# Gated expert rows added by scatter to residual rows in memory, and a query bias taken out of the matmul loop

## The diff under test

A buffer that holds residual rows, and a bias that is added after the sum.

Each sequence of x is stored to memory after the first attention, in place of the zeros. The sum of the exponentials that the gate needs travels with each token's row through the dispatch (a row is 258 words wide, and an empty slot carries 1.0). VectorE takes the gate from the loaded slots, multiplies b2 by it, and makes gate * product + gate * b2 out of each expert's product; the indirect DMA then adds these rows to the residual rows (`compute_op=ALU.add`). After the last expert the rows are loaded straight into x, and the step that multiplied and added them on VectorE is gone. The one-row matmul leaves the loop of the query spectrum: VectorE multiplies bq by the zero-frequency row of the key spectrum once, sums it by head, and PE adds it to the correlation with one more matmul of one row. The two loops over experts on SyncE and VectorE are unrolled.

```diff
 FK = F // P
 CAP = B * TQ // E
 SLOTS = E * CAP
-ROW = D + 1
+ROW = D + 2
 NOBODY = 2 * B * TQ
 I = 704
 IK = (I + P - 1) // P
...
         (_, wtT, wf, of, oT) = carve(wbuf, [(4096,), (DK, P), (4, P), (2, DK, D), (2, DK, TQ)])
         (xh, prod, qs) = carve(wbuf, [(2, DK, TQ), (2, 4, D), (2, 2, D)])
+        dckw, = carve(wbuf[0:1, 4864:], [(B, D)])
         (corr, wts) = carve(wbuf, [(TQ,), (TOPK, TQ)])
         (u1, u2) = carve(wbuf, [(2, 2, D), (2, 2, D)])
...
                 eng.wait_ge(pKF, n - 1)
             eng.tensor_tensor(kv[:, n % 2].rearrange("p (b d) -> p b d", b=2), ps[0:TC, bank, :].rearrange("p (b d) -> p b d", b=2),
                               bkv[:, None, j * D:(j + 1) * D].broadcast_to([TC, 2, D]), ALU.add).then_inc(eKV[j], 1)
+        def gate_step(n, step):
+            return 2 * n + 2 * max(n - 2, 0) + step
         def spectrum(r, j, m=slice(0, 2)):
...
                 sp.dma_start(w1[:, e], a["w1"][e]).then_inc(ldw1[e], 16)
                 sp.dma_start(w2[:, e], a["w2"][e]).then_inc(ldw2[e], 16)
                 sp.dma_start(b2[:, e], a["b2"][e].partition_broadcast(P)).then_inc(ldb2[e], 16)
-            for e in range(B * TQ // (P * 4)):
-                sp.dma_start(ytok.rearrange("(e p t) d -> e p t d", p=P, t=4)[e], zeros[:, :, 0:D]).then_inc(yzeroed, 16)
             sp.wait_ge(wtail, 1)
             load_gu(sp, 0)
             sp.dma_start(w1a[:], a["w1a"]).then_inc(ld["w1a"], 16)
...
             sp.dma_start(idft[:], a["idft"]).then_inc(ld["idft"], 16)
             sp.dma_start(corrm[:], a["corrm"]).then_inc(ld["corrm"], 16)
             sp.dma_start(wdft[:], a["wdft"]).then_inc(ld["wdft"], 16)
-            for dst, src in ((bkv[:], a["bkv"].partition_broadcast(TC)), (bq[:], a["bq"]), (bo[:], a["bo"].partition_broadcast(P)), (dcrow[:], a["dcrow"])):
+            for dst, src in ((bkv[:], a["bkv"].partition_broadcast(TC)), (bq[:, 0:D], a["bq"]), (bq[:, D:2 * D], a["bq"]), (bo[:], a["bo"].partition_broadcast(P))):
                 sp.dma_start(dst, src).then_inc(ld["bias"], 16)
+            rows = xres.rearrange("(b t p) d -> b p t d", t=2, p=P)
+            for n in range(B):
+                sp.wait_ge(x1s.sem, x1s.at(Round(0, n, B)))
+                sp.dma_start(rows[n], x[:, 2 * n:2 * n + 2, :]).then_inc(xst, 16)
             for u in range(2):
                 for t in range(2):
                     sp.wait_ge(scat[u][t], 16 * (B // 2))
...
                 if nx.valid:
                     sp.wait_ge(pD.sem, pD.at(r))
                     sp.wait_ge(idk, r.n + 1)
+                    sp.wait_ge(gt, gate_step(r.n, 1))
                     load_dsp(nx)
                     sp.wait_ge(pG1.sem, pG1.at(r))
                     sp.dma_start(w1[:, r.parity], a["w1"][nx.n]).then_inc(ldw1[r.parity], 16)
...
             load_dsp(Round(0, 0, E))
             load_dsp(Round(0, 1, E))
-            rounds(sp, body, E, 0, E - 2, 1, (E - 2) // 2)
+            for n in range(E - 1):
+                body(Round(0, n, E))
             for u in range(2):
                 sp.wait_ge(stored[u], 2 * 16 * (E // 2))
-            yv = ytok.rearrange("(b t p) d -> b p t d", t=2, p=P)
             for n in range(B):
-                sp.dma_start(yg[:, 2 * n:2 * n + 2, :], yv[n]).then_inc(gath[n], 16)
+                sp.dma_start(x[:, 2 * n:2 * n + 2, :], rows[n]).then_inc(gath[n], 16)
             ov = out.rearrange("(b t p) d -> b p t d", t=2, p=P)
             def store(r):
...
             keys(Round(0, 1, B))
             scales1(2)
             gp.wait_ge(vpad, 16)
+            gp.memset(zeros[:, :, D + 1], 1.0)
             gp.memset(zerosid, NOBODY).then_inc(idset, 1)
             normalise(first, 0)
             normalise(first, 1)
...
                 gp.wait_ge(idk, r.n + 1)
                 gp.wait_ge(ye.sem, ye.at(r))
                 for t in range(CAP // P):
-                    gp.indirect_dma_start(out=ytok, out_offset=bass.IndirectOffsetOnAxis(ap=eids[:, bass.ds(r.n * 2 + t, 1)], axis=0),
+                    gp.indirect_dma_start(out=xres, out_offset=bass.IndirectOffsetOnAxis(ap=eids[:, bass.ds(r.n * 2 + t, 1)], axis=0),
                                           in_=yex[:, r.parity, t, :], in_offset=None, bounds_check=B * TQ - 1,
-                                          oob_is_err=False).then_inc(stored[r.parity], 16)
+                                          oob_is_err=False, compute_op=ALU.add).then_inc(stored[r.parity], 16)
             keep_ids(Round(0, 0, E))
             keep_ids(Round(0, 1, E))
...
             load_gu(gp, 1)
             gp.wait_ge(wp, 10)
             gp.dma_start(wnd, a["wd"].rearrange("(h p) i -> p h i", p=P)).then_inc(ld["wnat2"], 16)
-            gp.wait_ge(yzeroed, 16 * (B * TQ // (P * 4)))
+            gp.wait_ge(xst, 16 * B)
             for n in range(E):
                 give_back(Round(0, n, E))
...
                 for m in range(2):
                     o = ps[:, 6 + r.parity, m * D:(m + 1) * D]
                     for k in range(DK):
-                        ins = pe.matmul(o, xh[:, r.parity, k, m * P:(m + 1) * P], w1a[:, 0, k], start=(k == 0), stop=(m == 1 and k == 1))
-                    if m == 0:
-                        pe.matmul(o, dcrow[:], bq[:], start=False, stop=True)
+                        ins = mm(o, xh[:, r.parity, k, m * P:(m + 1) * P], w1a[:, 0, k], k, DK)
                 ins.then_inc(pQF.sem, 1)
             def spectra(r):
...
             pe.wait_ge(sp.sem, sp.at(Round(0, B - 1, B)))
             pe.wait_ge(ld["corrm"], 16)
             for j in range(4):
-                ins = mm(ps[:, 3, 0:TQ], pc[:, j].rearrange("p b h -> p (b h)"), corrm[:, j], j, 4)
+                pe.matmul(ps[:, 3, 0:TQ], pc[:, j].rearrange("p b h -> p (b h)"), corrm[:, j], start=(j == 0), stop=False)
+            pe.wait_ge(dcs, 2)
+            ins = pe.matmul(ps[:, 3, 0:TQ], dcq[:].rearrange("p b h -> p (b h)"), corrm[0:1, 0], start=False, stop=True)
             ins.then_inc(pCO.sem, 1)
             kv_freq(4)
             kv_freq(5)
...
                 act.wait_ge(ga.sem, ga.at(r, 4))
                 for t in range(2):
                     act.activation(gexp[:, t], ps[:, 7, t * E:(t + 1) * E], ACT.Exp, bias=ntop[:, t:t + 1],
-                                   accum_out=gsum[:, bass.ds(r.n * 2 + t, 1)]).then_inc(gx.sem, 1)
+                                   accum_out=xn2[:, r.parity, t, D + 1:ROW]).then_inc(gx.sem, 1)
             def body(r):
                 b, p, n, n2, n3, pp = r, r.shift(-1), r.shift(1), r.shift(2), r.shift(3), r.shift(-2)
...
                 body(Round(0, n, B))
-            dv.reciprocal(grec[:], gsum[:]).then_inc(bulk, 1)
-            dv.wait_ge(bulk, 1)
-            dv.tensor_scalar(grec[:], grec[:], gates4[:, 2:3], None, ALU.mult).then_inc(bulk, 1)
-            dv.tensor_scalar(keep[:], pos[:], float(CAP), None, ALU.is_lt).then_inc(bulk, 1)
-            dv.wait_ge(bulk, 3)
-            dv.tensor_tensor(gk[:], grec[:], keep[:], ALU.mult).then_inc(bulk, 1)
-            dv.wait_ge(bulk, 4)
             dv.tensor_scalar(clips[:], clips[:], QMAX, QMAX, ALU.mult, ALU.add).then_inc(sch, 1)
             dv.wait_ge(sch, 1)
             dv.reciprocal(clipr[:], clips[:]).then_inc(sch, 1)
...
                     for h in range(2):
                         dv.tensor_scalar(diag[:, h], ident[:], wsc[:, 2, h:h + 1], None, ALU.mult).then_inc(wp, 1)
+            def row_gates(r):
+                dv.reciprocal(dg[:, r.n], dsp[:, r.parity, :, D + 1]).then_inc(gt, 1)
+                dv.wait_ge(gt, gate_step(r.n, 1))
+                dv.tensor_scalar(dg[:, r.n], dg[:, r.n], gates4[:, 2:3], None, ALU.mult).then_inc(gt, 1)
+            def gated_bias(r):
+                dv.wait_ge(ldb2[r.parity], 16 * (r.half + 1))
+                dv.wait_ge(gt, gate_step(r.n, 2))
+                if r.n:
+                    dv.wait_ge(ye.sem, ye.at(r.shift(-1)))
+                for t in range(2):
+                    dv.tensor_scalar(b2g[:, t], b2[:, r.parity], dg[:, r.n, t:t + 1], None, ALU.mult).then_inc(gt, 1)
             def expert(r):
                 if r.valid:
                     dv.wait_ge(pD.sem, pD.at(r))
                     if r.shift(-2).valid:
                         dv.wait_ge(pG1.sem, pG1.at(r.shift(-2)))
                     dv.tensor_copy(dspT[:, r.parity].rearrange("p k s -> p (k s)"), ps[:, r.parity, :]).then_inc(eD.sem, 1)
+                    row_gates(r)
                 if r.static and 1 <= r.n <= 3:
                     quantise_one(r.n - 1)
                 q = r.shift(-2)
                 if q.valid:
+                    gated_bias(q)
+                    dv.wait_ge(gt, 2 * min(q.n + 3, E) + 2 * (q.n + 1))
                     dv.wait_ge(pG2.sem, pG2.at(q))
-                    dv.wait_ge(ldb2[q.parity], 16 * (q.half + 1))
                     if q.shift(-2).valid:
                         dv.wait_ge(stored[q.parity], 2 * 16 * q.half)
```

(46 more changed lines are left out.)

## What the kernel has to compute

```python
# x: (8, 256, 256); ctx: (8, 77, 256)
x = x + tanh(g_xattn[0]) * attention(layernorm(x), ctx)

h = layernorm(x).reshape(2048, 256)                 # first feed-forward
gates = softmax(h @ wg)                             # (2048, 8)
mask = one_hot(argmax(gates)); loc = cumsum(mask) - 1; mask = mask * (loc < 256)
hid = gelu(dispatched(h, mask) @ w1 + b1)
rows = hid @ w2 + b2                                # (8, 256, 256)
x = x + tanh(g_ffn[0]) * gates_of_choice * rows_back_to_tokens   # dropped tokens get 0

Q = layernorm(x) @ Wq + bq                          # second attention, heads of 16
K = pad(ctx @ Wk + bk); V = pad(ctx @ Wv + bv)
corr = irfft(rfft(Q) * conj(rfft(K))).mean(-1)
w, idx = top_k(corr, 5); w = softmax(w)
x = x + tanh(g_xattn[1]) * (sum_k w_k * roll(V, idx_k) @ Wo + bo)

x = x + tanh(g_ffn[1]) * int8_style_gated_ffn(layernorm(x))
```

## Baseline

| what | value |
|---|---|
| time, median of 3 runs | 458.32 us (457.52 to 458.48) |
| profiled execution, its own time | 458.09 us |
| span of its trace | 456.3 us |
| mean granted TensorE clock | 0.928 |
| PE busy | 406.9 us (89%) |
| VectorE (DVE) busy | 259.3 us (57%) |
| ScalarE (ACT) busy | 208.1 us (46%) |
| GpSimd (POOL) busy | 219.2 us (48%) |
| bytes written to memory | 11.14 MB |

### One profiled run, no edit

The page is one execution under the profiler, slowest core; times in us unless marked ns, Lnnn a source line. Parts: engine busy times, 40 slices in busy tenths (PEclk is TensorE's granted clock), DMA queues, the critical chain, the costliest instruction groups (busy, mean ns, idle before and its releaser), DMA issues.

```text
span 456.3 us, 6587 instructions
## 1 busy us (share of the span) xinstructions
PE 406.9 (89%) x2186; PEld 309.0 (68%) x2188; DVE 259.3 (57%) x504; ACT 208.1 (46%) x390; POOL 219.2 (48%) x356
## 2 busy tenths in 40 slices
PE   7999999999886799999999999899969995687494
PEld 7667778877775388888888885577636884232242
DVE  1577898999923254511101003497595885389785
ACT  3465686767652142221122204554223355786452
POOL 5359577888865410211011111576765663364053
PEclk9999999999998599999999999899988998599559
DMA  8229991000000227655463304200000000000023
GB/s 245 93 83 304 394 379 46 13 24 25 26 23 31 71 82 275 225 166 187 158 230 122 121 24 122 85 1 1 0 0 1 0 0 1 2 1 0 1 69 115
DMA packets 20974, 42.74 MB, mean 94 GB/s; under 512 B 2399, under 2 KB 15762, under 8 KB 18768
## 3 DMA queue, kind: packets, MB, share of 16 engines
q1 hardware_dynamic: 19056, 37.06, 24.3%
q0 software_dynamic: 1888, 5.30, 3.3%
HBM read 31.56 MB, written 11.14 MB: 94 GB/s over the span
## 4 chain that ended last, share of the span: by engine, by line
PE 63%; DVE 11%; issue 10%; POOL 9%; ACT 4%; DMA 1%; ACTq 0%; SPq 0%; POOLq 0%; DVEq 0%
PE ps L730 48%; PE ps L800 5%; PE ps L826 4%; POOL wbuf L665 3%; PE ps L763 2%; POOL rstd L529 2%; POOL wbuf L685 1%; DMA w0b<-in_w 1%; DVE wbuf L1847 1%; DVE hmaxs L1803 1%; DVE wbuf L1708 1%; PE ps L962 1%; DVE wbuf L1845 1%; DVE pool L1496 1%; PE ps L776 1%
## 5 line engine op out<-in xcount | busy, mean ns | idle before, releaser
L1330 ACT ACTIVATE pool<-ps,b 128x256 f32<-128x256 f32 x64 | 26.8, 471 | 70.5 <-PE ps L730 70.4
L730 PE MATMUL ps<-dspT,wbuf 128*128 128x256 f32 x256 | 57.0, 381 | 0.0
L730 PE MATMUL ps<-wbuf,pool 128*128 128x256 f32 x256 | 56.4, 379 | 0.0
L640 POOL DMA_INDIRECT expert_rows_by_token<-pool,eids x16 | 15.7, 982 | 82.1 <-DVE pool L1651 79.7
L1651 DVE TENSOR_TENSOR pool<-ps,b 128x512 f32<-128x512 f32 x8 | 5.5, 691 | 84.3 <-PE ps L730 84.3
L730 PEld LDWEIGHTS ps<-wbuf,pool 128*128 128x128 f32 x256 | 48.6, 190 | 6.6
L730 PEld LDWEIGHTS ps<-dspT,wbuf 128*128 128x128 f32 x256 | 48.4, 191 | 6.7 <-issue 0.3
L553 POOL TENSOR_TENSOR pool<-pool,rden 128x1232 f32<-128x1232 f32 x16 | 36.1, 2257 | 10.7 <-DVE rden L1512 10.7
L1230 ACT ACTIVATE xn<-x,nmr,rstd 128x256 f32<-128x256 f32 (+1 forms) x48 | 26.2, 594 | 24.5 <-POOL nmr L531 23.0
L1212 ACT COPY pool<-ps 104x512 f32<-104x512 f32 x48 | 26.5, 586 | 18.8 <-PE ps L826 18.8
L730 PE MATMUL ps<-w1b,w0b 128*128 128x512 bf16 (+1 forms) x94 | 24.6, 412 | 5.8 <-DVE w1b L1781 3.4
(11 more groups left out here) (228 smaller groups left out, 867.1 us busy)
## 6 DMA issues: line engine op xcount, KB each, us to landing
wbuf<-in_w SPq DMA_DIRECT2D x16, 1024.0 KB, 5.0
dispatched<-pool SPq DMA_DIRECT2D x4, 514.0 KB, 7.5
dsp<-dispatched SPq DMA_DIRECT2D x8, 257.0 KB, 5.6
expert_rows_by_token<-pool SPq DMA_DIRECT2D x4, 512.0 KB, 12.9
pool<-expert_rows_by_token SPq DMA_DIRECT2D x8, 256.0 KB, 5.3
out<-x SPq DMA_DIRECT2D x8, 256.0 KB, 2.2
x<-in_x SPq DMA_DIRECT2D x1, 1280.0 KB, 7.9
w0b<-in_w SPq DMA_DIRECT2D x4, 256.0 KB, 7.1
```

Source lines behind the costliest of these rows:

```text
L640: gp.indirect_dma_start(out=ytok, out_offset=bass.IndirectOffsetOnAxis(ap=eids[:, bass.ds(r.n * 2 + t, 1)], axis=0), in_=yex[:, r.parity, ...
L730: return pe.matmul(o, l, r, start=(k == 0), stop=(k == n - 1))
L1330: act.activation(hid[:, r.parity, f], ps[:, 2 + f // 2, (f % 2) * CAP:(f % 2 + 1) * CAP], ACT.Gelu_apprx_tanh, bias=b1[:, bass.ds(r.n * FK ...
```

## Measured

Change in run time: -0.86%.

The changed kernel takes 453.74 us (median of 20 runs, 452.02 to 457.36) against 458.56 us for the kernel before (20 runs). The ratio is 0.9914 with a 95% interval of 0.9894 to 0.9934, so it is faster by 3.0 to 4.9 us; the two medians lie 4.8 us apart. The 20 times of the changed kernel form two groups, 13 from 452.0 to 455.3 us and 7 from 456.9 to 457.4 us, the latter with a mean granted clock of 0.916 or 0.917 instead of 0.933 to 0.942; the profile is of a run of the first group, and why there is a second is not known.

A forecast was written before the change was run, and what follows sets the result against it. The prediction took PE, GpSimd and VectorE as about equally long in the query loop; 3.8 us gained less 0.6, 0.5 and 0.7 gave 2.0 us, with perhaps some tenths from the gates: 456.0 us, within 453.3 to 459.6.

The forecast's parts named there:

- three costs: Around the query loop: 0.6 us for the product, 0.5 us for the extra matmul, 0.7 us for the adding scatter.
- Three engines about equally long: Query loop behind the expert stage: PE, GpSimd and VectorE about equally long, at 4.29 us a sequence.
- The gain in the loop: Query loop: period falls from 4.29 to about 3.75 us, 0.55 us less, for seven sequences: 3.8 us gained.
- The product of bias and key spectrum: Ahead of the third sequence's statistics: two passes, about 4.8 us, mostly hidden behind PE's first two sequences; 0.6 us charged.
- The adding scatter: End of the expert stage: reading its destination takes 2 us more, about 1.3 us hidden, 0.7 us lost.
- The extra matmul in the correlation: In the correlation: one more matmul costs 0.5 us.
- The gates no longer prepared ahead of the experts: Ahead of the experts: dropping this preparation may add some tenths of a us to the gain.
- The sum: Whole change: 3.8 - 0.6 - 0.5 - 0.7 = 2.0 us gained, perhaps some tenths more from the gates.

## Review

### Why the prediction was right, and where its sizes were off

The forecast was 456.0 us in a range of 453.3 to 459.6, faster with a chance of 0.68. Measured were medians of 453.74 us against 458.56 us, and a ratio of 0.9914, near the lower end. The direction and the mechanism held: a shorter loop, less three costs. The sizes did not: the gain and all three costs were forecast too small, and that the time fell inside the range owes something to luck, since these errors partly cancel and 1.9 of the 5.4 us between the two profiles lie where nothing was forecast.

**Main cause.** In the query loop of the second attention two engines were full at the same pace. PE ran without a gap at 4.28 us a sequence, and VectorE was busy for 3.97 of 4.29 us and for the rest waited only for its own instructions. The change relieves both: PE loses the one-row bias matmul, VectorE the two gated additions. The loop then runs at 3.45 us, PE's sixteen matmul instructions back to back. That both reliefs are needed for the shorter period was measured. With the gated rows alone, and the bias still in the loop, the period stayed at 4.27 us and the time was 459.93 us, 1.0039 times the old one. With the bias alone taken out, PE waited 0.48 to 0.65 us in each of the last four sequences for rows that VectorE delivered every 4.29 us, and the time was 459.1 us, 1.0032 times the old one. Together: 0.9914. Each half also bears its own cost, the adding scatter in the one and the product in the other, so the periods and not the two times are the proof; with the bias alone taken out, PE did gain 2.27 us behind the last statistics, and the product cost more.

**Three engines about equally long.** The prediction said so of PE, VectorE and GpSimd, although the chain of waits named GpSimd alone. For PE and VectorE it is right, as the two halves showed. GpSimd was not a bound at 4.29 us: it waited 0.81 us in each sequence for VectorE's statistics, and in the changed kernel it does the same work in 3.33 us (305.35 to 308.68).

**The gain in the loop, forecast as 0.55 us for seven sequences, 3.8 us.** This is the term that was mis-sized most. The period fell by 0.82 us. Even the bias's own 0.70 us, which the prediction read from the rows, is more than 0.55 us, and around the bias the other matmuls run slower too: the eight instructions that take 1.72 us in one piece after the change (302.64 to 304.36) took 0.95 and 0.97 us on its two sides before (302.01 to 302.96 and 303.59 to 304.56), and the bias 0.63 us between them. The new period was estimated at about 3.75 us instead of being counted as PE's sixteen instructions, 3.45 us. On VectorE the relief was priced at 0.88 us, the pair undisturbed, but in the loop, with GpSimd's products beside it, the pair took 1.35 us. From the third sequence on to the correlation the kernel before needed 32.31 us (296.01 to 328.32) and the changed one 26.84 us (297.35 to 324.19): 5.47 us gained. The Trainium skill, "TensorE: Matmul & The Clock Gate", section "LDWEIGHTS (loading the stationary operand)", says that a weight load takes its time by columns and not by the rows of the contraction; the trace of the kernel before agrees, with 182 ns for the one-row load and 190 ns for one of 128 rows. The whole bias cost no less than a full matmul either: 0.63 us for its two instructions, where two of the eight in one piece take 0.43 us.

**The product of bias and key spectrum, charged 0.6 us.** Its length was forecast well (4.8 us; 2.26 and 2.27 us measured), its effect of 1.64 us was not. It was counted as a delay of VectorE's own next statistics, but its first instruction also stopped GpSimd: a subtraction of 0.20 us took 2.15 us, ending with it, and PE waited 1.17 us for the second sequence. With the product left out, the stretch from the first matmul of the loop to the correlation shrank by 1.64 us, though the whole time did not show it (454.43 us). The Trainium skill, "SBUF — State Buffer", section "Who interferes with whom", says that a VectorE instruction with two SBUF inputs contends with a GpSimd instruction that reads SBUF, and that a reduction does not. The trace of the changed kernel agrees with both: 2.15 us beside the product, and 0.69 us for the power operation on GpSimd beside the reduction, its usual length. With the bias alone taken out the first held again (2.16 us), the second is in doubt: the same power operation, begun beside the same reduction, stood at 3.37 us.

**The adding scatter, 2 us longer, of which 0.7 us on the path.** Measured with a plain scatter in its place: 1.92 us longer, 0.88 us of it at the loop's start. The forecast missed that the rest meets the product and delays the second sequence, so that the plain scatter gained another 1.02 us in the loop. This loss and that of the product lie in part in the same wait, ahead of the second sequence, and may not be added.

**The extra matmul in the correlation, 0.5 us.** Measured 0.63 us (326.11 to 326.74).

**The gates no longer prepared ahead of the experts, some tenths.** From the router's last positions to PE's next matmul, the first of the key spectrum's earlier half, it took 2.10 us before (149.99 to 152.09) and 1.20 us after (148.82 to 150.02). But PE then waited 0.55 us for the dispatched rows, and the first expert's first matmuls ran 8.48 instead of 7.51 us. At the second expert the lead was 0.28 us, less than the 0.64 us with which the profiled run had begun. So nothing of it was left there.

**The sum.** 0.88 us later at the start, 0.75 us more up to the third sequence (8.30 against 7.55 us, the shorter period already in it), 5.47 us less behind it and 0.63 us for the matmul give 3.2 us less, inside the measured 3.0 to 4.9 us. The rest of the difference between the two profiles, 0.3 us ahead of this stretch and 1.9 us behind the correlation, is no part of this sum. The latter lies in code that the change doesn't touch, where the granted clock was 0.86 and then 0.78 before (350 to 400 us, and on to the end) and 0.90 and 0.82 after; the same stretch, from the correlation to the end, took between 126.2 and 128.0 us in the six profiles without any order. Whether the change moves it stays open.

### What to carry to other kernels

When several engines of a loop are about equally full, a chain of waits can name just one of them, here GpSimd, which was not a bound: look in each engine's timeline for its busy time in a period, and forecast the new period as the longest that remains after the change, here PE's sixteen instructions. A change that relieves only one of two full engines leaves the period as it was, so test the halves before dropping either one. Work moved out of a loop to its head should not run where it blocks a neighbour that the first rounds need; here it cost 1.6 us beside a gain of 5.5 us.

### What the runs showed of the hardware

A VectorE instruction on a single partition (2,048 values, 2.26 us) was enough to hold up GpSimd: a subtraction of 0.20 us took 2.15 us beside it, and 2.16 and 2.20 us in two other runs that have it. In the kernel before with only the bias taken out, GpSimd's power operation, usually 0.69 us, stood at 3.37 us, through the reduction and the gated additions behind it, and PE waited 3.66 us:

```profile
290.97 3.37 POOL L530 TENSOR_TENSOR rstd<-vare,mhalf 128x2 f32<-128x2 f32 x1
```

In the changed kernel the same operation beside the same reduction took 0.69 us. Why it was held there isn't settled.

The adding indirect DMA took 1.54 us of GpSimd's time against 0.97 us, and the software queue moved 3,424 packets for 5.31 MB against 1,888 for 5.30 MB before. With only the adding taken out of the changed kernel, both were back, at 0.97 us and 1,888 packets.

After a longer wait of PE ahead of the loop the first sequences were slower: 16 instructions took 5.16 us after 2.19 us idle in the kernel before, and 6.36 us after 3.58 us with the gated rows alone, where the mean granted clock from 285 to 300 us was 0.77 instead of 0.89 of full speed. With the product left out they took 5.21 us after 2.94 us idle, at 0.89.
